# The sine products of a rotary embedding: two VectorE instructions for each half of the columns, or one with a reversed dimension

**Profile.** How to read it: one execution, slowest core, us unless ns; L and a number is a source line. 1 busy time by engine, 2 the same in 40 slices (tenths; PEclk the granted TensorE clock), 3 DMA queues, 4 the chain that set the end, 5 groups by cost and what they waited for, 6 DMA issues and landing times.

```text
span 3772.8 us, 160639 instructions
## 1 busy us (share of the span) xinstructions
PE 3613.5 (96%) x70220; PEld 2629.1 (70%) x70220; DVE 3193.1 (85%) x4678; ACT 2811.2 (75%) x4978; POOL 2403.1 (64%) x1986
## 2 busy tenths in 40 slices
PE   7999999959999999999999999999999999999997
PEld 2222222247888888888888888888888888888885
DVE  7999999668888888888888888888888888888884
ACT  3888888847777777777777777777777777777773
POOL 3100000067787778878787787778777787778883
PEclk7999999979999999999999999999999999999998
DMA  4110000024434444444444444444444444444442
GB/s 119 38 41 19 23 21 20 2 76 129 114 107 111 118 128 108 110 117 117 123 107 115 119 111 115 120 118 111 111 114 124 116 111 109 133 122 108 112 108 60
DMA packets 210249, 366.46 MB, mean 97 GB/s; under 512 B 37107, under 2 KB 81735, under 8 KB 209223
## 3 DMA queue, kind: packets, MB, share of 16 engines
q1 hardware_dynamic: 209482, 355.05, 35.4%
HBM read 236.73 MB, written 111.67 MB: 92 GB/s over the span
## 4 chain that ended last, share of the span: by engine, by line
PE 66%; DVE 6%; issue 2%; ACT 2%; POOL 2%; DMA 0%; DVEq 0%; POOLq 0%; SPq 0%; ACTq 0%
PE PA L1302 14%; PE PB L1378 10%; PE PD L1391 9%; PE PD L1330 7%; PE PB L1302 5%; PE PC L1352 5%; PE PC L1416 3%; PE PC L1425 3%; PE PA L1361 3%; DVE T L1655 3%; PE PC L1409 3%; DVE T L1660 3%; ACT SQ L1497 1%; PE PD L1294 1%; PE PC L1346 1%
## 5 line engine op out<-in xcount | busy, mean ns | idle before, releaser
L1212 POOL TENSOR_TENSOR T<-T 128x1024 f32<-128x1024 f32 x384 | 908.8, 2379 | 26.3 <-DVE T L1660 26.3
L1230 POOL TENSOR_TENSOR T<-T,rn 128x1024 f32<-128x1024 f32 x384 | 731.7, 1906 | 27.1 <-POOL rn L1223 0.4
L1302 PE MATMUL PA<-Wqkv,XS 128*128 128x512 f32 x2304 | 635.5, 411 | 10.8 <-DVE XS L1621 7.9
L787 ACT ACTIVATE E<-p_low 128x512 f32<-128x512 f32 x1024 | 556.1, 597 | 115.4 <-PE p_low L637 101.2
L716 DVE TENSOR_REDUCE negmax<-p_max 128x1 f32<-128x1024 f32 x512 | 589.1, 1217 | 20.1 <-PE p_max L616 20.1
L1302 PEld LDWEIGHTS PA<-Wqkv,XS 128*128 128x128 f32 x2304 | 418.5, 195 | 82.3 <-DVE XS L1621 10.7
L1668 DVE TENSOR_REDUCE ss<-SQ 128x32 f32<-128x2048 f32 x192 | 437.0, 2276 | 0.0
L1378 PEld LDWEIGHTS PB<-ET,VW 64*64 64x64 f32 x24576 | 377.6, 135 | 56.7 <-DVE T L1660 29.5
L1378 PE MATMUL PB<-ET,VW 64*64 64x32 f32 x24576 | 399.7, 220 | 18.0 <-DVE T L1660 8.7
L1330 PE MATMUL PD<-ident,T 128*128 128x128 f32 x3072 | 409.4, 276 | 6.2 <-POOL T L1230 5.0
L1391 PEld LDWEIGHTS PD<-Wo,OT 128*128 128x128 f32 x3072 | 367.5, 193 | 61.9 <-issue 61.7
(11 more groups left out here) (158 smaller groups left out, 6560.7 us busy)
## 6 DMA issues: line engine op xcount, KB each, us to landing
VW<-v_rows SPq DMA_DIRECT2D x768, 256.0 KB, 4.5
v_rows<-Vs SPq DMA_DIRECT2D x192, 512.0 KB, 6.0
Wraw<-in_Wqkv SPq DMA_DIRECT2D x40, 192.0 KB, 5.8
QA<-parts_q SPq DMA_DIRECT2D x384, 16.0 KB
KA<-parts_k SPq DMA_DIRECT2D x192, 32.0 KB
fs<-XC SPq DMA_DIRECT2D x48, 127.0 KB
parts_q<-AO SPq DMA_DIRECT2D x8, 384.0 KB, 2.6
parts_k<-AO SPq DMA_DIRECT2D x8, 384.0 KB, 3.3
```

The lines of the kernel that those rows point to most:

```text
L787: act.activation(E[:, s % 4, c, :], p_s[:, (64 * g + i) % NS, :], ACT.Exp, scale=DH ** -0.5)\
L1212: pool.tensor_tensor(out=t_, in0=t_, in1=T2[:, i * HALF:(i + 1) * HALF], op=ALU.add).then_inc(ad.sem, 1)
L1230: pool.tensor_tensor(out=t_, in0=t_, in1=rn[:, p, i * LH:(i + 1) * LH].unsqueeze(2).broadcast_to([P, LH, LD]), op=ALU.mult).then_inc(no.se ...
L1302: mm = pe.matmul(pair[:, half, :], XS[:, b, i, 1:P + 1], Wqkv[:, l % 2, j, lo:lo + 512], start=(k == 0), stop=(k == 2))
```

**Starting point.**

- time, median of 3 runs: 3771.01 us (3766.46 to 3773.81)
- profiled execution, its own time: 3774.6 us
- its span: 3772.8 us
- mean granted clock of TensorE: 0.984 of full
- PE busy over the span: 3613.5 us, 96%
- DVE busy: 3193.1 us, 85%
- ACT busy: 2811.2 us, 75%
- POOL busy: 2403.1 us, 64%
- PE busy between 1310 and 1920 us: 599.81 of 610 us
- DVE busy there: 523.84 of 610 us

**Computes.**

```python
def rotate_half(x):
    x1, x2 = jnp.split(x, 2, -1)
    return jnp.concatenate([-x2, x1], -1)

def attn_layer(x, Wqkv, qs, ksc, Wo):
    q, k, v = jnp.split(x @ Wqkv, 3, -1)
    q, k, v = (sh(q), sh(k), sh(v))
    q = l2norm(q) * qs
    k = l2norm(k) * ksc
    freqs, scale = rotary_tables(n)
    cos, sin = (jnp.cos(freqs), jnp.sin(freqs))
    q = q * cos * scale + rotate_half(q) * sin * scale
    inv = 1.0 / scale
    k = k * cos * inv + rotate_half(k) * sin * inv
    out = local_attention(q, k, v)
    return out.transpose(0, 2, 1, 3).reshape(b, n, INNER) @ Wo

for i in range(DEPTH):    # DEPTH = 6
    x = attn_layer(shift_tokens(x), Wqkv[i], q_scale[i], k_scale[i], Wo[i]) + x
    x = ffn_layer(shift_tokens(x), ln_g[i], ln_b[i], W1[i], b1[i], W2[i], b2[i]) + x
```

**Change tried.** In `rotate`, the loop over the two halves of a head becomes one `tensor_tensor`. The 64 columns of a head are seen as 2 x 32; the operand from PSUM has the dimension of two reversed, so that the upper half is read first. The element counts, the types, the waits and the place of the semaphore are as before; four sine instructions for each tile become two.

```diff
             if n > 0:
                 dve.wait_ge(ad.sem, ad.at(n - 1, i + 1))
-            for j in range(2):
-                e = dve.tensor_tensor(out=dst[:, :, j * hf:(j + 1) * hf], in0=src[:, :, (1 - j) * hf:(2 - j) * hf],
-                                      in1=tab[:, u % 2, 1, i, j * hf:(j + 1) * hf].unsqueeze(1)
-                                      .broadcast_to([P, LH, hf]), op=ALU.mult)
-            e.then_inc(t2.sem, 1)
+            swapped = src.rearrange("p h (j e) -> p h j e", j=2)[:, :, ::-1, :]
+            sines = tab[:, u % 2, 1, i, :].rearrange("p (j e) -> p j e", j=2).unsqueeze(1).broadcast_to([P, LH, 2, hf])
+            dve.tensor_tensor(out=dst.rearrange("p h (j e) -> p h j e", j=2), in0=swapped, in1=sines, op=ALU.mult)\
+                .then_inc(t2.sem, 1)
```

**Predicted.** The prediction took TensorE to set the pace in the layers, VectorE mattering where TensorE waits for it. With bounds of 12.7 us (loads) and 6.3 us (matmuls) it took about 8 us: 3771 - 8 = 3763 us, between 3754 and 3774.

**Effect.** The edit hardly moved the run time (-0.21%).

The changed kernel takes 3763.89 us (median of 16 runs, 3752.26 to 3768.09); the kernel before, measured beside it, 3769.49 us (median of 16, 3766.07 to 3774.67). The ratio is 0.9979, with a 95% interval of 0.9972 to 0.9986: about 0.2%, or 5.6 us by the medians. The profiled execution has a span of 3763.1 us against 3772.8. Of these 9.7 us, 4.1 are busy time of TensorE (3613.5 to 3609.4 us) for the same number of instructions; what made them is open. The gain is therefore taken from the medians, and from the traces the waits.

What follows compares the result with a forecast made beforehand.

Steps and rivals of the forecast that it cites:

- One instruction saves 0.07 us for each pair: VectorE's paired sine products: merging each pair takes 1.13 us instead of 1.20, so 0.14 us less for each tile.
- The rival in which the stream takes twice as long: VectorE's reversed read doubles the 1.13 us stream, 2.1 us more per tile, time near 3900 us; slower had chance 0.08.
- 27 us less of VectorE's time: VectorE over the whole kernel: 384 pairs x 0.07 us saved, most of it off the path.
- At most 12.7 us of it reach TensorE by the weight loads' waits: Weight loads ahead of the attention products: 91 waits for the sine line x 0.14 us bound the gain at 12.7 us.
- At most 6.3 us by the matmuls' waits: Attention matmuls waiting for the sine line: 45 waits x 0.14 us bound the gain at 6.3 us.
- About 8 us in all, 3763 us: Whole kernel: a gain of about 8 us taken from 3771 us; faster had chance 0.45.
- The gain might be lost in TensorE's next wait: TensorE after the attention products: its gain is lost in the next wait, giving no change; no change had chance 0.47.

**Why the prediction came true, and which of its terms were off.**

The main cause of the 5.6 us (3769.49 to 3763.89 us): VectorE's last sine product of a tile ends 0.14 us earlier, and in the 45 tiles in which TensorE's matmuls stood waiting to write PB again, TensorE starts its attention products that much earlier. TensorE's idle time ahead of those products fell from 18.0 to 12.7 us, and the part of it that waits for the sine product from 8.7 to 2.6. A small reduction of 0.26 us in every tile, put ahead of that sine product, made the kernel 19.6 us slower than the same reduction put just behind it. For work of this size, the time at which the product ends counts, not VectorE's load.

- *One instruction saves 0.07 us for each pair, if the reversed dimension streams like a plain one.* It held. From the start of the sine products to the next instruction were 1.20 us, and are 1.13 us. The new instruction, which reads its fp32 PSUM operand with a reversed dimension, has a median of 1212 to 1214 ns, and the cosine product over the same 1024 columns, which reads forward, has 1214 to 1224. The rival in which the stream takes twice as long is refuted by this. Its price, a time near 3900 us, did not follow from its sum: 13 us of VectorE's time in a tile and 2.1 more only about fill the 15 us of a tile. The Trainium skill, "VectorE: DVE Perf Modes", section "Rules for kernel authors", advises to minimize the number of operations where VectorE's operations are chained. The trace agrees, with 0.07 us for each instruction that went.
- *27 us less of VectorE's time.* Its busy time fell by 23.3 us (3193.1 to 3169.8); the expected 27 us counted from start to start. Most of it stayed off the path, as predicted: VectorE now waits 9.9 us longer for ScalarE's exponentials and 6.9 us longer for TensorE's last feed-forward product.
- *At most 12.7 us of it reach TensorE by the weight loads' waits (91 times 0.14).* These waits fell by 9.3 us, from 29.5 to 20.2, and 87 of them remain. In one tile followed in both traces the wait went from 0.43 to 0.29 us, by just 0.14. Not each gave the whole 0.14 us: the mean is 9.3 / 91 = 0.10. In the 45 tiles in which the matmuls waited too it was 0.14, in the other 46 about 0.05, as in 41 of those VectorE sits idle for ScalarE between the two pairs and the first pair's saving only lengthens that. No matmul waited in those 46 tiles, so what the loads gained there is no gain in time.
- *At most 6.3 us by the matmuls' waits (45 times 0.14).* This bound held, and was nearly reached. By name, 8.7 us were put down to the sine product before, and none after, but what is left of such a wait, 0.20 - 0.14 = 0.06 us, is too short to be named. The idle time from all causes less the named ones leaves 12.7 - 8.5 - 1.6 = 2.6 us, so these waits fell by 6.1 us.
- *About 8 us in all, 3763 us.* The medians taken side by side differ by 5.6 us, so the gain was put too high by 2.4 us. That the time, 3763.89 us, lies within 1 us of the forecast is in part luck: the first measurement of the kernel before, 3771.01 us, from which the 8 us were taken, lay 1.5 us above its later median. The error lies in choosing a value between two bounds, of which the upper, from the loads, counts waiting that matmuls still running hide. The lower one, 6.3 us, was the better forecast.
- *The gain might be lost in TensorE's next wait*, which was held nearly as likely as a gain. It was not: the interval of the ratio, 0.9972 to 0.9986, lies below 1. TensorE's waits for the rotated heads are 5.0 and 4.7 us, those for the transposed attention 1.6 and 1.6, and the idle time ahead of the attention products that nothing in the profile explains is 7.7 and 8.5 us, before and after. These move by less than 1 us each.

Half of the change alone, for PA or for PB, came out at ratios of 0.9996 (0.9987 to 1.0005) and 0.9990 (0.9982 to 0.9999), too close to tell apart by time. With either half the matmuls' waits for the sine product fell from 8.7 to 5.6 us, by 3.1 each, and with both by 6.1. So by these waits each half gave half of the gain.

**What to carry to other kernels.**

Value a saving on an engine that is not the bottleneck by how often the bottleneck waits for that very instruction: 27 us of VectorE's time were worth 5.6 us here, where 45 waits of matmuls times 0.14 us give 6.3, and 0.26 us for each tile cost 19.6 us more ahead of the releasing instruction than behind it. Behind it work is cheap only while the engine has room: an added product that took 1.32 us in the mean tile made the kernel 3867.52 us long though it stood behind. Read the gain from the bottleneck's whole idle time ahead of its instruction, not from the part that bears the releaser's name, which drops short remainders, and count the waits of matmuls rather than those of weight loads, which matmuls still running can hide. To shorten such a chain, first move out from in front of the semaphore all that can run behind it, then merge instructions.

**What the runs showed of the hardware.**

A VectorE product of only 128 columns with two fp32 inputs in SBUF, added just ahead of the last sine product of each tile, took 281 to 2477 ns, median 1122. In one instance it started at 1902.33 us, 0.04 us behind the start of a GpSimd (POOL) product that ran until 1902.29 + 2.36 = 1904.65, and ended at 1904.80. It was so in all the tiles: each of the 192 started while a POOL instruction ran and ended 0.15 us behind the end of it, but for one that took 0.07 us longer. Placed behind the sine product, 151 of 192 did the same, and the 41 that met no POOL instruction took 279 to 283 ns. A VectorE reduction of 192 columns with one SBUF input, ahead of the sine product, took 335 to 346 ns in every tile, and the sine products, whose one input lies in PSUM, 1207 to 1217 ns, with POOL busy for as long (2399.8 us and 2402.5 us, against 2404.0). So the two-input product waited for POOL's instruction to end. With this product as the added instruction the kernel took 4010.74 us (ahead of the sine product) and 3867.52 us (behind it), against 3781.37 and 3761.75 us with the reduction.

The Trainium skill, "SBUF — State Buffer", section "SBUF: two separate sides", says that a VectorE operation with two SBUF inputs and a GpSimd operation that reads SBUF exclude each other for the whole instruction. The trace agrees, with the durations above for VectorE's side of it.
